# First layer in staggered turns: state sum and gate product from TensorE and VectorE to GpSimd

### Which function is being tuned?

```python
forget_gate = sigmoid(x_ri @ Wf + bf + 2.0)
input_gate = sigmoid(x_ri @ Wi + bi)
delta = softplus(x_ri @ Wd + bd) * 0.1
Bx_r = Br * x_r - Bi_ * x_i
Bx_i = Br * x_i + Bi_ * x_r
inp_r = delta[..., :c] * input_gate[..., :c] * Bx_r
inp_i = delta[..., c:] * input_gate[..., c:] * Bx_i
...
def step(h_state, _):
    h_r, h_i = h_state
    Ah_r = Ar * h_r - Ai * h_i
    Ah_i = Ar * h_i + Ai * h_r
    return ((fg_r * Ah_r + inp_r, fg_i * Ah_i + inp_i), None)
(h_r, h_i), _ = jax.lax.scan(step, h0, None, length=T)
```

### What was edited?

The first layer is written as turns i from -3 to 33. In one turn each engine does steps of several units: an entry (name, k) in V_ORDER, A_ORDER or P_ORDER is the step of unit i + k. The state sum is two operations on GpSimd (S0, S1) in place of the products with identity matrices on TensorE, and GpSimd also computes fm, c2M and c1M; ScalarE prepares t1 = -nt - 1 for c1M. (The signs of the tables are changed to match.) pM is split into pM2 and pM1. D, E, b4, e4, b and a lie in the two PSUM banks that also hold the softplus, which are named bank0 and bank1. VectorE's operations whose two inputs are both in SBUF (w, nT, n1, n2, av) come one after the other; S0 waits for n2 and not for av. x comes one unit at a time into 6 buffers in place of 3 buffers of two units; xnT and fi have 3 buffers in place of 2, nt, d and c1M 2 in place of 1. The pipeline's waits for the tables are moved with the steps. The copy into ot walks its elements in another order, with the writes innermost over pixel columns. `settled(k)` lets VectorE wait for all but its k last operations.

```diff
-P_STEPS = "fs p nt d".split()
-V_STEPS = "m1 m2 g nT c1M v T2 c1N c2N b4 e4 pN c2M b a pM beta alpha w av n1 n2".split()
-V = {n: i + 1 for i, n in enumerate(V_STEPS)}
-KV = len(V_STEPS)
-A_STEPS = "ev fi0 fi1 sp tt st D E TT sT sq".split()
-A = {n: i + 1 for i, n in enumerate(A_STEPS)}
-KA = len(A_STEPS)
-KP = len(P_STEPS)
+V_ORDER = (("c1N", 0), ("c2N", 0), ("b4", 0), ("pN", 0), ("e4", 0), ("b", 0), ("v", 0), ("pM2", 0), ("a", 0), ("pM1", 0), ("beta", 0), ("alpha", 0),
+           ("w", 0), ("nT", 1), ("n1", 0), ("n2", 0), ("av", 0), ("g", 1), ("m2", 1), ("m1", 1), ("T2", 1))
+A_ORDER = (("TT", 0), ("D", 0), ("E", 0), ("st", 0), ("sq", 0), ("xn", 3), ("fi0", 2), ("t1", 1), ("tt", 1), ("fi1", 2), ("sp", 1), ("sT", 1))
+P_ORDER = (("fs", 2), ("S0", 0), ("S1", 0), ("c2M", 1), ("fm", 0), ("nt", 2), ("p", 2), ("d", 2), ("c1M", 2))
...
+        bank0, bank1 = pD[:, 0, :], pD[:, 1, :]
...
-            def a_sum(u):
-                pe.wait_ge(v_done, vn(u, "n1"))
-                for i in range(2):
-                    component(pZ, i, "nident", n1, i, True)
-                pe.wait_ge(v_done, vn(u, "n2"))
-                component(pZ, 0, "ident", n2, 1, False)
-                component(pZ, 1, "nident", n2, 0, False).then_inc(pe_m, 1)
...
+            for i in range(FIRST_TURN, LAST_TURN):
+                u = i + 3
+                if 0 <= u < UNITS:
+                    pe.wait_ge(a_done, an("xn", u))
+                    after(pe, a_done, an("fi1", u - 1))
+                    half(u, 0)
+                u = i
+                if 0 <= u < UNITS:
+                    after(pe, ot_done, u)
+                    pe.wait_ge(v_done, vn("av", u))
+                    for j in range(2):
+                        pe.matmul(pO[:, j, :], s["ident"][:, :], av[:, j * 512:(j + 1) * 512], start=True, stop=False)
+                        for w in range(4):
+                            pe.matmul(pO[:, j, w * P:(w + 1) * P], staged_x(s, u)[:, (4 * j + w) * P:(4 * j + w + 1) * P], s["ident"][:, :],
+                                      start=False, stop=False, is_transpose=True)
+                u = i + 1
+                if 0 <= u < UNITS:
+                    pe.wait_ge(v_done, vn("m1", u))
+                    component(0, "ident", m1, 0, True)
+                    component(1, "ident", m1, 1, True)
+                    component(0, "nident", m2, 1, False)
+                    component(1, "ident", m2, 0, False).then_inc(pe_bx, 1)
+                u = i
+                if 0 <= u < UNITS:
+                    pe.wait_ge(p_done, pn("fm", u))
+                    for j in range(2):
+                        last = pe.matmul(pO[:, j, :], s["ident"][:, :], fm[:, j * 512:(j + 1) * 512], start=False, stop=True)
+                    last.then_inc(pe_fin, 1)
+                u = i + 3
+                if 0 <= u < UNITS:
+                    pe.wait_ge(a_done, an("fi0", u))
+                    half(u, 1)
+                u = i + 2
+                if 0 <= u < UNITS:
+                    after(pe, v_done, vn("alpha", u - 1))
+                    for bank in range(2):
+                        pe.matmul(pD[:, bank, :], s["ones"][:, :], view(s["b_parts"][:, 2 * C:2 * C + 1], [0, 4], [1, C]), start=True, stop=False)
+                        for w in range(4):
+                            last = pe.matmul(pD[:, bank, w * C:(w + 1) * C], xnT[u % NG][:, 4 * bank + w, :],
+                                             s["wd"][:, :], start=False, stop=w == 3)
+                    last.then_inc(pe_d, 1)
+                    after(pe, v_done, vn("v", u - 1))
+                    for w in range(SW):
+                        last = pe.transpose(pT[:, w // 4, w % 4 * P:(w % 4 + 1) * P], xnT[u % NG][:, w, :], s["ident"][:, :])
+                    last.then_inc(pe_xn, 1)
...
+            wait_tables(act, tab_out, (0, TBLOCKS))
+            for i in range(FIRST_TURN, LAST_TURN):
+                u = i
+                if 0 <= u < UNITS:
+                    act.wait_ge(v_done, vn("nT", u))
+                    step("TT", u, TT, nT, ACT.Square)
+                    act.wait_ge(v_done, vn("g", u))
+                    act.wait_ge(p_done, pn("d", u))
+                    step("D", u, bank0, d[u % 2], ACT.Square)
+                    act.wait_ge(a_done, an("D", u))
+                    step("E", u, bank1, bank0, ACT.Square)
+                    after(act, p_done, pn("c2M", u - 1))
+                    step("st", u, st, nt[u % 2], ACT.Square, bias=s["half"][:, :])
+                    act.wait_ge(v_done, vn("T2", u))
+                    step("sq", u, sq, T2, ACT.Square, bias=s["half"][:, :])
...
+                    step("xn", u, flat(xnT[u % NG][:, :, :]), staged_x(s, u), ACT.Identity,
+                         bias=s["nmr_c"][:, b:b + 1], scale=s["rstd_c"][:, b:b + 1])
...
+                    step("fi0", u, flat(fi[u % NG][:, 0:4, :]), flat(pG[:, :, :]), ACT.Sigmoid)
...
+                    step("t1", u, t1, nt[u % 2], ACT.Identity, scale=-1.0, bias=s["minus"][:, :])
...
-                tts(w2c(fm[:, :]), view(fi[u % 2][:, 0, 0:1], [2 * C, SW], [CH, 2], [1, CH]), banks(pZ), ALU.mult).then_inc(fm_done, 1)
...
-                step("c1M", lambda: tsc(c1M, nt, -1.0, d, ALU.add, ALU.mult))
...
-                step("c2M", lambda: tsc(c2M, st, -0.25, d, ALU.add, ALU.subtract))
...
-                step("pM", lambda: tts(two("pM1"), view(b_, [0, 2], [1, HALF]), two("c1M"), ALU.mult))
...
+            wait_tables(v, tab_out, (6, TBLOCKS))
+            for i in range(FIRST_TURN, LAST_TURN):
+                u = i
+                if 0 <= u < UNITS:
+                    Ar, Ai = (tab[u // B % 2][:, k, :] for k in range(2))
+                    settled()
+                    step("c1N", u, tsc(c1N, nT, -1.0, bank0, ALU.add, ALU.mult))
+                    v.wait_ge(a_done, an("sT", u))
+                    settled()
+                    step("c2N", u, tsc(c2N, sT, -0.25, bank0, ALU.add, ALU.subtract))
+                    v.wait_ge(a_done, an("sq", u))
+                    settled(0)
+                    step("b4", u, tsc(bank0, sq, 0.75, bank1, ALU.add, ALU.subtract))
+                    settled(0)
+                    step("pN", u, tts(two("pN1"), view(bank0, [0, 2], [1, HALF]), two("c1N"), ALU.mult))
+                    settled()
+                    step("e4", u, tsc(bank1, T2, 1.0, bank1, ALU.add, ALU.mult))
+                    settled(0)
+                    step("b", u, tsc(bank0, pN2, 1.0, bank1, ALU.add, ALU.subtract))
+                    v.wait_ge(pe_bx, u + 1)
+                    settled()
+                    step("v", u, tts(w2c(VV), w2c(SP), banks(pT), ALU.mult))
+                    v.wait_ge(p_done, pn("c2M", u))
+                    settled()
+                    step("pM2", u, tsc(pM2, c2M, -0.25, bank0, ALU.add, ALU.mult))
+                    settled()
+                    step("a", u, tsc(bank1, pN1, 1.0, bank1, ALU.add, ALU.subtract))
+                    v.wait_ge(p_done, pn("c1M", u))
+                    settled()
+                    step("pM1", u, tts(pM1, bank0, c1M[u % 2], ALU.mult))
+                    settled()
+                    step("beta", u, tts(beta, bank1, pM2, ALU.add))
+                    settled()
+                    step("alpha", u, tts(alpha, bank1, pM1, ALU.add))
+                    settled()
+                    step("w", u, tts(w2c(SP), pair(beta), w2c(VV), ALU.mult))
+                if 0 <= i + 1 < UNITS:
+                    v.wait_ge(a_done, an("tt", i + 1))
+                    v.wait_ge(p_done, pn("d", i + 1))
+                    settled()
+                    step("nT", i + 1, tsc(nT, d[(i + 1) % 2], 2.0, tt, ALU.mult, ALU.subtract))
+                if 0 <= u < UNITS:
+                    after(v, p_done, pn("fm", u - 1))
+                    settled(1 if u + 1 < UNITS else 0)
+                    step("n1", u, tts(w2c(N1), w2c(SP), pair(Ar), ALU.mult))
+                    settled()
+                    step("n2", u, tts(w2c(N2), w2c(SP), pair(Ai), ALU.mult))
+                    after(v, pe_fin, u)
+                    settled()
+                    step("av", u, tts(w2c(AV), pair(alpha), w2c(VV), ALU.mult))
+                u = i + 1
+                if 0 <= u < UNITS:
+                    Br, Bi = (tab[u // B % 2][:, k, :] for k in (3, 4))
+                    v.wait_ge(a_done, an("sp", u))
+                    settled()
+                    step("g", u, tts(wc(SP), wc(flat(pD[:, :, :])), fi[u % NG][:, :, C:2 * C], ALU.mult))
+                    if u % B == 0:
+                        v.wait_ge(t_in[u // B % 2], (u // B // 2 + 1) * 16)
+                    v.wait_ge(pe_xn, u + 1)
+                    settled()
+                    step("m2", u, tts(w2c(M2), w2c(xn), pair(Bi), ALU.mult))
+                    settled()
+                    step("m1", u, tts(w2c(M1), w2c(xn), pair(Br), ALU.mult))
+                    v.wait_ge(a_done, an("E", u))
+                    settled()
```

(264 more changed lines are left out.)

158 lines of the change are left out of this document (24 added, 134 removed).

### What did one profiled run look like?

The page is one execution under the profiler, slowest core; times in us unless marked ns, Lnnn a source line. Parts: engine busy times, 40 slices in busy tenths (PEclk is TensorE's granted clock), DMA queues, the critical chain, the costliest instruction groups (busy, mean ns, idle before and its releaser), DMA issues. The chain is left out here.

```text
span 1263.2 us, 12219 instructions; the slowest of 8 cores (1250.6 to 1263.2 us)
## 1 busy us (share of the span) xinstructions
PE 1061.8 (84%) x4146; PEld 642.5 (51%) x4146; DVE 997.4 (79%) x1416; ACT 771.0 (61%) x868; POOL 419.2 (33%) x355
## 2 busy tenths in 40 slices
PE   6777069989989898989898998933999999987986
PEld 3322045656555555556565655512454444437886
DVE  2777749999999999999999999933778888753433
ACT  2777646766676766667676667610566666774442
POOL 0455623131313122221313131302344444425775
PEclk9666569999999999999999999975899999997998
DMA  7689650342152233530534214029677777618998
GB/s 218 232 305 316 212 159 17 109 144 81 62 179 92 91 105 108 162 108 32 164 108 139 87 62 145 17 92 201 151 175 175 175 175 176 148 42 207 322 301 236
DMA packets 123612, 190.36 MB, mean 151 GB/s; under 512 B 3890, under 2 KB 96972, under 8 KB 117406
## 3 DMA queue, kind: packets, MB, share of 16 engines
q1 hardware_dynamic: 123550, 189.58, 51.2%
HBM read 117.47 MB, written 72.09 MB: 150 GB/s over the span
## 5 line engine op out<-in xcount | busy, mean ns | idle before, releaser
L1010 PE MATMUL pC<-xn,tp 112*128 112x512 f32 x512 | 235.1, 613 | 0.0
L845 POOL TENSOR_TENSOR tmp<-fi 128x512 f32<-128x512 f32 x32 | 40.7, 1271 | 497.6 <-DVE n L824 482.9
L1195 POOL TENSOR_SCALAR xn<-xg,rstd_x,nmr_x 112x1024 f32<-112x1024 f32 (+1 forms) x128 | 105.8, 846 | 200.4 <-PE pC L1010 115.8
L1010 PEld LDWEIGHTS pC<-xn,tp 112*128 112x128 f32 x512 | 96.9, 195 | 109.9 <-issue 107.6
L632 PE MATMUL pZ<-n,nident 128*128 128x512 f32 x192 | 97.3, 616 | 60.4 <-DVE n L823 60.3
L721 ACT ACTIVATE tmp<-tmp 128x512 f32<-128x512 f32 x128 | 77.1, 626 | 99.8 <-POOL tmp L848 98.8
L603 PE MATMUL pZ<-first,xnT 128*128 128x256 f32 x512 | 134.9, 387 | 0.0
L1164 DVE TENSOR_TENSOR hs<-zt,pC 64x512 f32<-64x512 f32 x128 | 86.8, 679 | 30.3 <-ACT zt L1055 27.7
L701 ACT ACTIVATE fi<-pZ 128x1024 f32<-128x1024 f32 x64 | 65.5, 1024 | 73.4 <-PE pZ L603 72.9
L603 PEld LDWEIGHTS pZ<-first,xnT 128*128 128x128 f32 x512 | 99.7, 195 | 20.1 <-issue 0.7
L1055 ACT ACTIVATE zt<-pC 64x512 f32<-64x512 f32 x128 | 75.8, 593 | 55.8 <-PE pC L1010 44.7
(11 more groups left out here) (147 smaller groups left out, 2292.4 us busy)
## 6 DMA issues: line engine op xcount, KB each, us to landing
xg<-x SPq DMA_DIRECT2D x32, 896.0 KB, 7.1
stage<-tabs SPq DMA_DIRECT2D x16, 1280.0 KB, 7.7
stage<-in_x SPq DMA_DIRECT2D x8, 2048.0 KB, 11.4
stage<-in_x SPq DMA_DIRECT2D x16, 1024.0 KB, 10.4
x<-ot SPq DMA_DIRECT2D x8, 2048.0 KB
x1t<-x1n SPq DMA_DIRECT2D x32, 512.0 KB, 10.1
out_y<-x1t SPq DMA_DIRECT2D x32, 512.0 KB, 7.6
tp<-in_taps SPq DMA_DIRECT2D x32, 448.0 KB, 4.0
```

Source lines behind the costliest of these rows:

```text
L1010: last = pe.matmul(pC[c // 2 % NPS][:, c % 2, :, :], tp[g % NTP][:, cc, dist, :], xn[g % 2][:, cc, :, :, dist:dist + K], start=dist == 0, ...
L1195: p.tensor_scalar(view(dst[:, 0, b, 0, to:to + 1], [K + 1, BLK], [BLK * B * (K + 1), CG], [1, k1 - k0]), src[:, :, b, :, k0:k1], rstd[0:KI ...
```

### How fast was the old version?

| what | before |
|---|---|
| median of 3 runs | 1259.49 us |
| profiled execution: its time, and the span of its slowest core | 1265.12 us, 1263.2 us |
| VectorE (DVE) busy in the span | 997.4 us (79%) |
| TensorE (PE) busy | 1061.8 us (84%) |
| ScalarE (ACT) busy | 771.0 us (61%) |
| GpSimd (POOL) busy | 419.2 us (33%) |
| DMA, mean | 151 GB/s |

### What was predicted before the run?

The prediction took VectorE to bound the first layer: about 18.1 us a unit plus 0.4 us for collisions makes 18.5 us; 31 units save 64 us, a longer fill returns about 6 us, giving 1201 us, range 1183 to 1230 us.

### Did it help?

Run time went down by 3.8%.

The changed kernel takes 1213.74 us (median of 4 runs, 1208.52 to 1249.21), the kernel before 1259.45 us beside it. The ratio is 0.9618 with a 95% interval of 0.9592 to 0.9645: 48.1 us less (1259.45 x 0.0382); the two medians differ by 45.7 us. The profiled execution took 1208.52 us, its slowest core 1206.3 us.

A forecast was written before the change was run, and what follows sets the result against it.

The forecast's parts named there:

- VectorE sets the pace, before and after: First layer: VectorE was said to set the pace, busy for 194.19 of 200 us, one unit lasting 20.57 us.
- VectorE's own need, 18.1 us a unit: First layer, VectorE alone: 2.9 us of operations and wait removed from 20.57 us, 0.4 us taken back, about 18.1 us.
- The two operations: VectorE in the first layer: the gate product fm and one more full-width operation go, 1.14 us each per unit.
- The wait ahead of fm: VectorE's wait for TensorE's sum, said to go with fm: 18.3 us over 29 units, 0.63 us each.
- The 0.4 us taken back for steps that wait on the one before: VectorE's new order: some steps now wait for the one just before them, adding 0.4 us a unit.
- GpSimd's load fits: GpSimd in the first layer: 12.7 us of work plus 5.1 us of exclusion is 17.8 of 18.1 us, just enough.
- 0.4 us a unit for collisions at the edges: GpSimd against VectorE operations with two SBUF inputs: if they exclude each other, some edge collisions add 0.4 us a unit.
- 6 us for a longer fill: Start of the first layer's pipeline: filling three turns ahead instead of one returns about 6 us of the saving.
- The clock as the way to slower: TensorE granted less than 1.00, its work past 21 us a unit, ending near 1300 us; chance of slower overall 0.06.

### Why was the prediction right, and where it was off?

The main cause of the measured gain (48 us by the ratio, 46 by the medians): VectorE bounds the first layer, and the change takes two full-width operations of 1.14 us a unit off it (the gate product fm, and one more on balance: c1M and c2M go to GpSimd while the wide pM is split into two half-width ones), with the wait of 0.5 us that stood ahead of fm. That is 2.8 us; steps that wait for the one before them took back 0.1 us, and a collision with GpSimd 1.08 us. The unit falls from 20.57 to 18.91 us; 31 units at 1.66 are 51 us. On every core the layer, from the last step of the input's scale factors to the start of the last copy of its output, went from between 684 and 686 us to 635 us. The rest of the kernel kept its length: from the end of that copy to the end of the span 419.3 us before and 418.3 after, on the slowest cores; the last step of the scale factors, ahead of the layer, ended at 150 to 158 us before and at 150 to 152 us after, over the cores.

The direct test of the gate product: in a kernel that had the staggered turns but not the collision (GpSimd's sum fs moved behind the state sum S1), the gate product was moved back from GpSimd to VectorE, and two GpSimd operations, fs and c2M, were made to wait for it. The time rose from 1179.06 to 1213.51 us and the unit from 17.84 to 18.97. The other full-width operation and the wait have no run of their own: that kernel's 18.97 us are 1.60 less than the 20.57 before, and by the starts in the timelines 1.14 of them are the other operation and 0.5 the wait.

- **VectorE sets the pace, before and after.** Right. It was busy 198.13 of 200 us in the layer after the change, waits for GpSimd included (1.08 us a unit). What shows it is that the unit followed VectorE's work: 1.07 us less without the collision, 1.13 us more with the gate product on it again.
- **VectorE's own need, 18.1 us a unit.** Near, with two of its terms mis-sized. With fs moved out of the way the unit was 17.84 us. The two operations were sound. The wait ahead of fm was taken as 0.63 us, a mean over 29 units; in the full units it was 0.46 us, and the mean holds one of 5.53 us at the layer's end. In the timeline of the kernel before:

```profile
505.32 1.22 DVE L768 TENSOR_TENSOR fm<-fi,pZ 128x1024 f32<-128x1024 f32 x1 [0.46 <-PE pZ L632]
...
836.84 1.22 DVE L768 TENSOR_TENSOR fm<-fi,pZ 128x1024 f32<-128x1024 f32 x1 [5.53 <-PE pZ L632]
```

The 0.4 us taken back for steps that wait on the one before was too much by 0.3: by the distances of starts such steps lose 0.43 us a unit in the new order (0.18, 0.13 and 0.12 at b4, pN and b), and they lost 0.3 in the old one.

- **GpSimd's load fits: 12.7 us of work and the stretch of 5.1 us in which it is shut out, 17.8 in all.** The work is 12.5 us by the rows (eight operations of 1.27 and one of 2.36). It does fit: even with a unit of 17.84 us it stood idle 4.4 us a unit ahead of S0, for most of VectorE's stretch.
- **0.4 us a unit for collisions at the edges.** This term failed in size: it was 1.08. The mechanism, exclusion of a GpSimd operation and a VectorE operation with two SBUF inputs, is shown: GpSimd's sum of the forget gates, fs, beside VectorE's w took 2.34 us for 1.27, and VectorE's nT behind it 1.75 for 0.68. What I had not worked out is where fs would fall. It is released by the second half of the gates from ScalarE, at the same moment as w, in the middle of the turn; it isn't at an edge of GpSimd's work but alone between two idle times. So an operation of 1.27 us cost VectorE 1.08 us, and it did so every turn. With fs moved behind the state sum S1, where VectorE is in products that read PSUM, nT took 0.68 us, the unit 17.84 us and the kernel 1179.06 us.
- **Releasing the state sum's first operation, S0, before the stretch ends.** It is neither a gain nor a loss: with S0 made to wait for av, the last operation of the stretch, the kernel took 1210.93 us, the same within the interval.
- **6 us for a longer fill.** Too much. The layer gained 49 to 51 us of the 51 that the units give, so fill and drain together cost up to some 2 us. The fill is longer: the last step of the scale factors is 25.0 us ahead of the first operation of the first full turn, where it was 13.6 us. But the drain is shorter: from the last m1 to the start of the last copy of the output it is 23.4 us, where it was 32.1.
- **The clock as the way to slower.** It did not come: TensorE, at 169.65 busy of 200 us in place of 184.67, was still granted 1.00 in that stretch.

The step that failed most is thus the size of the collisions, 1.08 us a unit for 0.4. With -0.3 us in VectorE's own need it makes the unit 18.9 us instead of 18.5, 13 us in 31 units, of which the cheaper fill returns 4 to 5. That leads from the forecast 1201 us to about 1210 us; the profiled execution took 1208.52 us, the median is 1213.74. In the two runs near that median one core was 4.7 and 8.3 us behind the next; no trace of them is kept, so these last 4 us stay open. That the misses had opposite signs is luck: it brought the time nearer to the forecast than the size of the collisions alone would have.

On the exclusion the Trainium skill, SBUF — State Buffer, in the part on SBUF's two separate sides, says that of a VectorE operation with two SBUF inputs and a GpSimd operation that reads SBUF, whichever starts first has the shared port pair for its whole instruction and the other blocks completely. The traces agree that one of two such operations keeps its length and the other waits for its end: where w kept its 1.21 us, fs took 2.34 us, and in turns where fs kept its 1.27 us, w took 2.33 us. The starts of fs and w are too close (0.02 us or less) to tell which was first; nT, which started 1.13 us after fs, waited for it.

### What carries over to other kernels?

When VectorE is the bound and work goes to GpSimd, count two things: what leaves VectorE, and which GpSimd operation is released during VectorE operations with two SBUF inputs. What matters is what VectorE does next. fs, of 1.27 us, became ready together with the first operation of such a stretch and cost VectorE 1.08 us in every turn; the state sum's S0 became ready beside the last one and cost it nothing, as VectorE went on with operations that read PSUM; and fs itself was free when it ran beside those. A release in the middle of the stretch was not tried. To find such a wait, look for operations of either engine that last longer than others of the same shape: here that was the wait, and the profile counts it as busy.

### What did the runs show that I had not expected?

- The order of a tie doesn't matter. Whether fs or w comes first, VectorE loses 1.08 to 1.10 us in a turn; the loss only moves between w and nT.
- With the gate product on VectorE, TensorE's granted clock in the stretch from 400 to 600 us was 0.95 with 172.97 us busy, while the changed kernel had 1.00 with 169.65. VectorE was busy 198.25 of these 200 us and the unit was longer by no more than the one operation, so the time shows little or nothing of it; its cause stays open.
- ScalarE's copy into ot, whose elements the change walks in another order (writes now next to each other, reads from PSUM 128 elements apart), takes 1.02 us in place of 1.98. ScalarE was busy for 136 to 140 of 200 us in the layer and not the bound, so little of this should be in the result; no run tests it by itself.
